# An unread full product in cycles without experts, values between the scores beside sorted pairs, and spread indirect transfers

**Profiler page.** One profiled execution on the slowest core, in us unless ns is written; L12 is line 12 of the kernel. 1 busy time (PEld: TensorE's weight loads), 2 busy tenths in 40 slices (PEclk: granted clock), 3 DMA queues, 4 the chain that ended last, 5 costly groups with the idle time before them and its releaser, 6 DMA issues.

```text
span 1326.5 us, 19943 instructions
## 1 busy us (share of the span) xinstructions
PE 1059.8 (80%) x6404; PEld 512.7 (39%) x6404; DVE 887.7 (67%) x1747; ACT 779.8 (59%) x1555; POOL 599.6 (45%) x982
## 2 busy tenths in 40 slices
PE   4667787788878888888888888888887689857886
PEld 2222233211322144444443444444434344545664
DVE  6857687765776567777775777777756550246986
ACT  2167685655565557777675657777756466533332
POOL 4524564000003235555466575555667755525221
PEclk9588698755675579999897879999978888979998
DMA  4426555510111123543342335434333333545653
GB/s 123 120 80 221 177 177 181 152 31 11 45 41 47 49 76 103 148 131 108 109 123 96 106 99 144 137 114 115 123 105 94 107 121 101 166 135 177 194 180 99
DMA packets 102334, 154.73 MB, mean 117 GB/s; under 512 B 16524, under 2 KB 65480, under 8 KB 102232
## 3 DMA queue, kind: packets, MB, share of 16 engines
q1 hardware_dynamic: 86200, 99.61, 24.7%
q0 software_dynamic: 16032, 53.86, 12.8%
HBM read 108.36 MB, written 44.54 MB: 115 GB/s over the span
## 4 chain that ended last, share of the span: by engine, by line
PE 49%; DVE 23%; POOL 8%; issue 7%; ACT 7%; DMA 5%; SPq 1%; DVEq 0%; POOLq 0%; ACTq 0%
PE ps L667 18%; PE ps L652 16%; DVE mxp L1051 16%; ACT probs L910 5%; DVE mid_lo L1290 3%; POOL xs_dram L1485 2%; PE ps L631 2%; PE ps L716 2%; DMA w<-w_dram,wrow 2%; PE ps L793 2%; PE ps L657 2%; DVE mid_hi L1289 1%; POOL got L1501 1%; PE ps L633 1%; PE ps L632 1%
## 5 line engine op out<-in xcount | busy, mean ns | idle before, releaser
L1051 DVE TENSOR_REDUCE mxp<-ps 128x1 f32<-128x512 f32 x1024 | 656.7, 685 | 282.6 <-PE ps L652 279.4
L910 ACT ACTIVATE probs<-ps 128x512 f32<-128x512 f32 x1024 | 555.9, 595 | 323.7 <-PE ps L657 321.9
L652 PE MATMUL ps<-K,Q 24*128 24x512 f32 x1024 | 302.0, 579 | 185.0 <-DVE mxp L1051 122.6
L667 PE MATMUL ps<-probs,V 128*32 128x512 f32 x2048 | 334.2, 731 | 0.0
L652 PEld LDWEIGHTS ps<-K,Q 24*128 24x128 f32 x1024 | 118.7, 213 | 522.4 <-DVE mxp L1051 424.6
L657 PE MATMUL ps<-Q,K 32*128 32x512 f32 x1024 | 297.3, 574 | 2.6 <-ACT probs L910 2.6
L910 ACT ACTIVATE mid<-ps,w 128x256 f32<-128x256 f32 (+1 forms) x244 | 130.2, 534 | 107.7 <-PE ps L633 54.2
L1422 POOL TENSOR_TENSOR mid_lo<-mid,mid_hi 128x256 fp32r<-128x256 f32 x162 | 118.0, 728 | 13.1
L1421 POOL CAST mid_hi<-mid 128x256 fp32r<-128x256 f32 x162 | 65.2, 403 | 123.2 <-ACT mid L910 123.0
L1409 POOL TENSOR_TENSOR mxb<-mx,beta_bc 128x16 f32<-128x16 f32 x32 | 7.2, 225 | 244.8 <-DVE mx L1059 244.7
L657 PEld LDWEIGHTS ps<-Q,K 32*128 32x128 f32 x1024 | 110.0, 208 | 17.3 <-ACT probs L910 8.5
(11 more groups left out here) (244 smaller groups left out, 1270.8 us busy)
## 6 DMA issues: line engine op xcount, KB each, us to landing
w<-w_dram SPq DMA_DIRECT2D x32, 516.0 KB, 3.8
K<-k_dram SPq DMA_DIRECT2D x128, 96.0 KB
w_dram<-w SPq DMA_DIRECT2D x16, 512.0 KB, 4.0
o_dram<-oT SPq DMA_DIRECT2D x32, 256.0 KB, 2.1
Q<-q_dram SPq DMA_DIRECT2D x128, 48.0 KB
xs<-xs_dram SPq DMA_DIRECT2D x45, 128.0 KB, 3.0
es_dram<-erow SPq DMA_DIRECT2D x45, 128.0 KB, 2.1
w_raw<-in_L_ffn_W SPq DMA_DIRECT2D x16, 256.0 KB, 4.1
```

The source lines that it names most:

```text
L652: mm(a_bank(("max", c, k, i)), Q[wm % BUFS][s, P * nt:P * (nt + 1)], K[wm % BUFS][s, HALF * mh:HALF * (mh + 1)], start=True, stop=True).th ...
L667: m = mm(ps[STRIP * j:STRIP * (j + 1), O_BANK, :], V[:, w // (2 * NG), at:at + STRIP], probs[:, c % 2, j, :], start=(mt == 0), stop=(mt == ...
L910: return act_fn(dst, b_bank(key)[part, cols] if src is None else src(b_bank(key)), func, **kw).then_inc(sig("b_drained"), 1)
L1051: red(mxp[:, wm % 2, i // 2, i % 2, 2 * k + j:2 * k + j + 1], a_bank(("max", c, k, j)), X, ALU.max).then_inc(sig("a_drained"), 1)
```

**Starting point.**

| | before |
|---|---|
| time, median of three | 1327.94 us (1318.28 to 1333.5) |
| the profiled execution: time, span | 1328.53 us, 1326.5 us |
| granted TensorE clock, mean | 0.832 |
| PE busy | 1059.8 us (80%) |
| VectorE (DVE) busy | 887.7 us (67%) |
| ScalarE (ACT) busy | 779.8 us (59%) |
| GpSimd (POOL) busy | 599.6 us (45%) |
| chain that ended last | PE 49%, DVE 23%, POOL 8%, issue 7%, ACT 7%, DMA 5% |

**Task.**

```python
mod = (_silu(L0_c) @ L0_wmod).reshape(L0_c.shape[0], 6, 1, -1)
sa, ca, ga, sb, cb, gb = (mod[:, 0], mod[:, 1], mod[:, 2], mod[:, 3], mod[:, 4], mod[:, 5])
...
h = _layernorm(x, axis=-1) * (1 + ca) + sa
x = x + ga * _L0_attn_ref(h, ...)
h = _layernorm(x, axis=-1) * (1 + cb) + sb
x = x + gb * _L0_ffn_ref(h, ...)

# in _L0_attn_ref
attn = jnp.einsum('bhnd,bhmd->bhnm', q, k) * (SCALE / TEMPERATURE)
attn = attn * alpha[None, :, None, None] + beta[None, :, None, None]
attn = jax.nn.softmax(attn, axis=-1) * gamma[None, :, None, None]
...
enhanced_v = v * (1.0 + ka)
out = jnp.einsum('bhnm,bhmd->bhnd', attn, enhanced_v)

# in _L0_ffn_ref
t = (x @ W_in + b_in).reshape(B * S, -1)
probs = jax.nn.softmax(t @ W_gate + b_gate, axis=-1)
topv, topi = jax.lax.top_k(probs, TOP_K)
topv = topv / jnp.sum(topv, axis=-1, keepdims=True)
route = jnp.zeros_like(probs).at[jnp.arange(t.shape[0])[:, None], topi].set(topv)
mid = jax.nn.relu(jnp.einsum('nd,edh->neh', t, W1) + b1)
eout = jnp.einsum('neh,ehd->ned', mid, W2) + b2
out = jnp.einsum('ne,ned->nd', route, eout).reshape(B, S, -1) @ W_out + b_out
```

**Modification.**

- `warm`: in each cycle from 0 to 255 that has neither an up nor a down product, TensorE also multiplies the identity (128x128) with 256 columns of `wmod`, in float32, into the bank of the down products. Nobody reads the result and nobody is told of it. Those cycles are 0 to 100, 152 to 164 and 216 to 228.
- The pairs of a sorted batch start one cycle later and run at 5 in 4 cycles in all three batches (before: 1 per cycle in two, 3 in 2 cycles in the third): cycles 101 to 148, 165 to 212 and 229 to 276. The dense pairs follow at one per cycle, 277 to 340, and the list ends 9 cycles later.
- In cycles with sorted pairs the products with V stand between the two quads, and the pairs come after; before, the first pair stood between the quads and the products with V came last. With dense pairs the old order stays.
- Scatters: two a cycle in place of three. Fetches of result rows: one a cycle in place of two, and VectorE adds them four cycles later, one a cycle.
- The last half (`h` = 7) has its second stage spread over 29 cycles by `R_LAST` instead of 17 by `R`; all users of `R` take `stage(h)`.

```diff
@@ -40,6 +40,7 @@
...
 MIDS = 6
+WARM = 256
@@ -54,9 +55,10 @@
...
 UPS = BLOCKS * CH
-SORT = dict(count=17, rank=19, slots=20, scatter=24, up=36)
+SORT = dict(count=17, rank=19, slots=20, scatter=24, up=37)
 X1S = 5
 GBUFS = 6
+ADD_AFTER = 4
@@ -78,8 +80,7 @@
...
 for b in range(SORTED):
-    pace = 2 if b < SORTED - 1 else 3
-    UP_AT += [batch_start(b) + SORT["up"] + 2 * i // pace for i in range(SBLOCKS * CH)]
+    UP_AT += [batch_start(b) + SORT["up"] + 4 * i // 5 for i in range(SBLOCKS * CH)]
 UP_AT += [UP_AT[-1] + 1 + i for i in range(UPS - len(UP_AT))]
@@ -122,6 +123,12 @@
...
+
+R_LAST = dict(load=1, invert=11, den=12, proj=14, moments=15, norm=17, turn=19, win=21, logits=22, gate=23, rturn=28, b2=29)
+
+
+def stage(h):
+    return R if h < HALVES - 1 else R_LAST
@@ -151,11 +158,15 @@
...
     for name in names:
-        EXTRA[half_start(h) + R[name]].append(("p_" + name, h))
+        EXTRA[half_start(h) + stage(h)[name]].append(("p_" + name, h))
     if h >= FIRST_DENSE:
...
+
+for c in range(CYCLES):
+    if not UPS_IN[c] and not DOWNS_IN[c]:
+        EXTRA[c].append(("warm",))
 for n in range(NS):
@@ -180,15 +191,11 @@
...
     second = [("up", f) for f in UPS_IN[c][1:]] + [("down", f) for f in DOWNS_IN[c][1:]]
-    now = [("quad", c, 0)] if scores else []
-    now += first if first and scores else values
-    if scores:
-        now.append(("quad", c, 1))
     if not scores:
-        return now + EXTRA[c] + first + second
-    now += second + EXTRA[c]
-    now += values if first else []
-    return now
+        return values + EXTRA[c] + first + second
+    if any(width(f // CH) > SLOT for _, f in first):
+        return [("quad", c, 0)] + first + [("quad", c, 1)] + second + EXTRA[c] + values
+    return [("quad", c, 0)] + values + [("quad", c, 1)] + first + second + EXTRA[c]
@@ -206,7 +213,7 @@
...
             A_AT[piece] = len(A_AT)
-        elif piece[0] not in ("pv", "down"):
+        elif piece[0] not in ("pv", "down", "warm"):
             B_AT[piece] = len(B_AT)
@@ -420,17 +427,17 @@
...
                 i = c - batch_start(b) - SORT["scatter"]
-                if 0 <= 3 * i < COLS:
-                    return b, range(3 * i, min(3 * i + 3, COLS))
+                if 0 <= 2 * i < COLS:
+                    return b, range(2 * i, 2 * i + 2)
             return None, ()
...
                 i = c - combine_start(b) - delay
-                if 0 <= i < NT:
-                    return b, i
-            return None, None
+                if 0 <= i < COLS:
+                    return b, i // 2, i % 2
+            return None, None, None
@@ -573,7 +580,7 @@
...
                         sp.dma_start(xg[:, :, :], a["L0_attn_x"][h // 2][HALF * (h % 2):HALF * (h % 2 + 1)].rearrange("(t p) c -> p t c", p=P)).then_inc(sig("xg_loaded"), 16)
-                    if r == R["load"]:
+                    if r == stage(h)["load"]:
                         for p in range(2):
@@ -891,6 +898,8 @@
...
                         down(piece[1])
+                    elif piece[0] == "warm":
+                        mm(bank(D_BANK)[:, 0:WARM], ident[:, :], wmod[:, 0:WARM], start=True, stop=True)
                     elif piece[0] == "xturn":
@@ -1257,22 +1266,17 @@
...
             def combine(c):
-                b, t = combine_step(c, 2)
+                b, t, k = combine_step(c, ADD_AFTER)
                 if b is None:
                     return
-                h = 2 * b + t // HT
+                h, i = 2 * b + t // HT, COLS * b + 2 * t + k
                 at = x1[:, h % X1S, t % HT, :]
...
                     dve.wait_ge(sig("x1b_ready"), h + 1)
-                for k in range(2):
-                    i = COLS * b + 2 * t + k
-                    dve.wait_ge(sig(f"got{i % GBUFS}"), 16 * (i // GBUFS + 1))
-                    m = stt(at, got[:, i % GBUFS, :], shares[:, b % 2, NT * k + t:NT * k + t + 1], at, ALU.mult, ALU.add)
-                    if k == 0:
-                        m.then_inc(sig("half_combined"), 1)
-                        dve.wait_ge(sig("half_combined"), NT * b + t + 1)
-                    else:
-                        m.then_inc(sig("combined"), 1)
+                if k == 1:
+                    dve.wait_ge(sig("half_combined"), NT * b + t + 1)
+                dve.wait_ge(sig(f"got{i % GBUFS}"), 16 * (i // GBUFS + 1))
+                stt(at, got[:, i % GBUFS, :], shares[:, b % 2, NT * k + t:NT * k + t + 1], at, ALU.mult, ALU.add).then_inc(sig("combined" if k else "half_combined"), 1)
@@ -1486,20 +1490,19 @@
...
             def fetch_rows(c):
-                b, t = combine_step(c)
+                b, t, k = combine_step(c)
                 if b is None:
                     return
-                if t == 0:
+                if t == 0 and k == 0:
                     last = first_block(b + 1)
...
                     pool.wait_ge(sig("es_stored1"), 16 * (last // 2))
-                for k in range(2):
-                    i = COLS * b + 2 * t + k
-                    if i >= GBUFS:
-                        o = i - GBUFS
-                        pool.wait_ge(sig("half_combined" if o % 2 == 0 else "combined"), o // 2 + 1)
-                    nc.gpsimd.indirect_dma_start(got[:, i % GBUFS, :], None, es_dram[b % 2][:, :],
-                                                 bass.IndirectOffsetOnAxis(slots[:, b % 2, NT * k + t:NT * k + t + 1], 0)).then_inc(sig(f"got{i % GBUFS}"), 16)
+                i = COLS * b + 2 * t + k
+                if i >= GBUFS:
+                    o = i - GBUFS
+                    pool.wait_ge(sig("combined" if o % 2 else "half_combined"), o // 2 + 1)
+                nc.gpsimd.indirect_dma_start(got[:, i % GBUFS, :], None, es_dram[b % 2][:, :],
+                                             bass.IndirectOffsetOnAxis(slots[:, b % 2, NT * k + t:NT * k + t + 1], 0)).then_inc(sig(f"got{i % GBUFS}"), 16)
@@ -1526,16 +1529,16 @@
...
                     tt(xg[:, :, :], xg[:, :, :], bproj_g[:, b, :].unsqueeze(1).broadcast_to([P, HT, C]), ALU.add).then_inc(sig("xg_ready"), 1)
-                if r == R["norm"]:
+                if r == stage(h)["norm"]:
                     pool.wait_ge(sig("var2"), HT * (h + 1))
...
                     tt(rstd2[:, :], rstd2[:, :], root[:, 0:HT], ALU.pow).then_inc(sig("std2"), 1)
-                if r == R["win"] + 1 and h >= FIRST_DENSE:
+                if r == stage(h)["win"] + 1 and h >= FIRST_DENSE:
                     pool.wait_ge(sig("b_drained"), B_AT["p_win", h] + 1)
...
                     tt(t_lo[:, i, :], t_raw[:, :], t_hi[:, i, :].bitcast(F32), ALU.subtract).then_inc(sig("t_split"), 1)
-                if r == R["win"] + 3:
+                if r == stage(h)["win"] + 3:
                     pool.wait_ge(sig("h2_normed"), HT * (h + 1))
...
```

More of the change, by code:

```diff
@@ L583, in _ @@
                         sp.dma_start(oc[:, :], o_h[:, 0:HD, :]).then_inc(sig("o_loaded"), 16)
-                    if r == R["rturn"] + 1 and h >= FIRST_DENSE:
+                    if r == stage(h)["rturn"] + 1 and h >= FIRST_DENSE:
                         sp.wait_ge(sig("b_drained"), B_AT["p_rturn", h] + 1)
@@ L587, in _ @@
                     if h < FIRST_DENSE:
-                        done = c == combine_start(h // 2) + 2 + 4 * (h % 2) + 4
+                        done = c == combine_start(h // 2) + ADD_AFTER + COLS // 2 * (h % 2 + 1)
                         if done:
@@ L1025, in _ @@
                         ka(piece)
-                    else:
+                    elif piece[0] != "warm":
                         second_stage(piece)
@@ L1031, in _ @@
                 for h in range(HALVES):
-                    if c == half_start(h) + R["gate"] + 1:
+                    if c == half_start(h) + stage(h)["gate"] + 1:
                         act.wait_ge(sig("logits_shifted"), h + 1)
@@ L1140, in second_steps @@
             def second_steps(h, r, gap):
-                if r == R["invert"] and gap == 1:
+                if r == stage(h)["invert"] and gap == 1:
                     dve.wait_ge(sig("sums_loaded"), 16 * (h + 1))
                     nc.vector.reciprocal(den[:, :], den[:, :]).then_inc(sig("sums_inverted"), 1)
-                if r == R["moments"]:
+                if r == stage(h)["moments"]:
                     if gap == 0:
@@ L1149, in second_steps @@
                         ch.did(nc.vector.bn_stats(st2[:, t, :], x1[:, h % X1S, t, :]))
-                if r == R["moments"] + 1 and gap == 0:
+                if r == stage(h)["moments"] + 1 and gap == 0:
                     need(dve, "h2_normed", HT * h)
@@ L1154, in second_steps @@
                         nc.vector.bn_aggr(mv2[:, t, :], st2[:, t, :]).then_inc(sig("var2"), 1)
-                if r == R["norm"] + 1:
+                if r == stage(h)["norm"] + 1:
                     if gap == 0:
@@ L1161, in second_steps @@
                         tsc(xn[:, t, :], x1[:, h % X1S, t, :], mv2[:, t, 0:1], rstd2[:, t:t + 1], ALU.subtract, ALU.mult).then_inc(sig("h2_normed"), 1)
```

(2 more changed lines are left out.)

**Forecast.** Slow cycles were taken as bound by the TensorE-VectorE exchange, with VectorE's floor at 2.74 us a cycle. Savings of 50 + 10 + 13 + 5 = 78 us, taken as 72, gave 1256 us, range 1218 to 1298.

**Outcome.** Change in run time: -8.7%.

The changed kernel takes 1215.26 us (median of four, 1201.78 to 1219.57) against 1330.72 us for the kernel before in the same session: a ratio of 0.913, 95% interval 0.9033 to 0.9227. The forecast was 1256 us with a range from 1218, so the gain of 115 us is larger than the 72 us forecast, and the time lies just under the range. The profiled execution took 1212.89 us, with a span of 1211.1 us.

What follows compares the result with a forecast made beforehand.

Steps and rivals of the forecast that it cites:

- the length of a cycle at the full clock, and the cycles counted: Attention without experts: the product lifts the clock, a cycle takes about 3.5 us, 0.6 us saved in some 85 cycles, 50 us.
- The price of the product: Cycles with the unread product: under 0.5 us a cycle, mostly in TensorE's idle time, already counted in the 3.5 us.
- The named way to the slow side: Clock stays near 0.64, product adds about 0.5 us to each of 127 cycles: 1345 us; slower by over 1%, chance 0.09.
- The schedule without the product: The forecast's terms beside the 50 us: 10 us at borders, 13 net for the third batch, 5 for the last half.
- Third batch: At 1.25 pairs a cycle, down from 1.5: 5.9 us a cycle becomes 4.6 over 28 cycles, saving about 30 us.
- Given back behind the attention: 8 pairs moved behind the attention, some 2 us each with weight waits, return 17 of the third batch's 30 us.
- the spread of the last half: Last half's spread second stage hides waits such as that of 4.72 us for the sums: 5 us saved.
- Batch borders: At 4.7 us a cycle, they lose part of their stalls to spread transfers, against denser pairs there: 10 us for both.
- The cut from 78 us to 72 us: Whole kernel: the summed saving of 78 us was lowered to 72 us because each term may fall short.

**Why the forecast had the direction and the mechanism right and the size too small.**

**The main cause of the gain is the unread product, by TensorE's clock.** Put alone on the kernel before, it takes the time from 1331.76 to 1249.71 us; taken out of the changed kernel, it leaves 1290.2 us where the changed kernel takes 1215.26. In the attention without experts the granted clock, a mixture of 1.2 and 2.4 GHz at 0.64 of full speed at 300 to 400 us, rises to 0.98, close to 2.4 GHz throughout, and the score products shrink from 689 to 495 ns. The kernel before already showed both levels without any product: its cycles 48 to 64 took 4.26 us each at 0.50, its cycles 24 to 32 took 3.11 us each at 1.00.

With the same product cut to 24 of 128 rows the kernel took 1294.33 us, as without a product. TensorE was then busy for the whole of cycles 48 to 64, and the clock stood at 0.50. So in these cycles the number of rows decides and the busy share does not. The Trainium skill, page "TensorE: Matmul & The Clock Gate", Part 1, says that the default state is throttled and that activity releases it, and puts this down to how busy TensorE has been. The trace agrees that added work releases it (0.64 before, 0.98 after); it does not agree that the busy share measures that work, with 100% busy at 0.50 over 24 rows and 91% busy at 1.00 over 128.

**The step that failed: the length of a cycle at the full clock, and the cycles counted.** The forecast took 3.5 us for a cycle without experts and 85 such cycles, 50 us in all. The product alone was worth 79.6 us in the traces. Two things were mis-sized.
- The cycle measured 3.13 us at 300 to 400 us, against 4.12 before; in the mean of cycles 8 to 96 it went from 4.05 (356.0 / 88) to 3.31 (291.5 / 88), a saving of 0.73 us and not 0.6, 64.5 us in all. VectorE needs 4 x 684 ns = 2.74 us a cycle, and its waits for TensorE were what could go: 24.5 us of 100 before, 6.2 after; in cycles 48 to 64, at the full clock throughout, a cycle takes 2.83 us. The forecast put the cycle three quarters of the way from this floor up to the 3.74 us of a cycle with experts, with no reading of what would keep it off the floor.
- The two long stretches with pairs are another 15.1 us shorter with the product alone (7.7 and 7.4), with the clock up from 0.93 and 0.95 to 0.98 and 1.00. The forecast had no term for it. The first part lies where the half clock of the cycles without experts reached 23 us into the next stretch; that the product caused the second part is not shown.

**The price of the product** was forecast as under 0.5 us a cycle, mostly inside TensorE's idle time. It occupies TensorE for 0.70 us a cycle (89.1 us over 127 cycles), more than forecast, and is nearly all hidden: 8 cycles at the full clock took 24.9 us without it and 25.6 with it, and over 24 rows, at half clock in both kernels, 16 cycles took 68.2 us with and without it. The named way to the slow side, a clock that stays down with 0.5 us more in each of 127 cycles, did not happen; where the clock did stay down, over 24 rows, the kernel was no slower than without a product.

**The schedule without the product** was forecast at 28 us: 10 at the batch borders, 30 in the third batch, 17 given back behind the attention, 5 for the last half. Timed without the product it is 41 us by the medians and 37 by the ratio of 0.9718, and the two traces that both have the product differ by 35.8 us. Two parts came close, the third batch by errors that cancel and the borders for a wrong reason.
- Third batch, 30 us forecast: cycles 224 to 256 went from 160.1 to 128.6 us, 31.5 us. The agreement is luck. The forecast went from 5.9 us a cycle, read where the batch was slowest, to 4.6, over 28 cycles, which is 36 us and not 30 (and 8 pairs at 2 us are 16 and not 17); the 32 cycles went from 5.0 to 4.0 us each. The slower pace causes 27.9 us of it: with the old pace of 3 pairs in 2 cycles the same cycles take 156.5 us.
- Given back behind the attention, 17 less 5 us forecast: 7.3 us measured. With the old pace in the third batch, so that 7 pairs fewer stand there, this part takes 179.2 us and not 186.9. How much of that is the pairs is open, as kernels with the pairs in the same place took 177.8 to 192.5 us for it. The 5 us for the spread of the last half do not show: with its pieces spread but the third batch at the old pace this part takes 179.2 us beside 179.6 before. A wait for the store of the last unit is still there, now ahead of the load of a block's tokens in SyncE's queue.
- Batch borders, 10 us forecast: 31.7 us came in at the two borders themselves (38.7 and 39.0 us to 23.0 each), where no pairs run any more, and 18.2 us went back in the denser stretches beside them (218.4 and 217.1 us with the product alone on the old schedule, 227.5 and 226.2 in the changed kernel), which nets 13.5 us. The forecast credited the spread transfers. With the transfers back at three scatters and two fetches a cycle the two borders take 28.3 and 27.6 us, but the kernel takes 1215.43 us: in all they are worth nothing measurable.
- The order of the pieces had no term at all in the forecast, and the denser pace needs it. With the first pair between the two quads (the groups of score products of a cycle) again and the products with V last, the changed kernel takes 1253.14 us, 27 us more by the ratios and 38 us more than the kernel with the old transfers, which was timed beside it; cycles 96 to 152 take 249.6 us and not 227.5, and VectorE waits 72.7 us and not 50.3 for score products in them. Its ratio of 0.933 is hardly under the 0.9408 of the product alone, so under the old order the rest of the new schedule gained about 1%, within the intervals of the two. That the six wide matmuls of an up and a down product between the quads delay the next score products fits this, but no run isolated it from the later place of the products with V.

The effects add: the ratios of 0.9408 with the product alone and 0.9718 with the rest alone are gains of 5.9 and 2.8%, together the 8.7% of the whole change. The cut from 78 us to 72 us, taken because terms may fall short, went the wrong way: the largest of them was short itself.

What stays open is how the gain of the order splits between its two moves, what the spread of the last half does alone, what the product over 24 rows does at the borders, and what sets the granted clock behind the attention, where the same pairs took 177.8 us at 0.92 and 186.9 us at 0.88.

**What to carry to other kernels.**

A stage in which TensorE is busy with thin products may run at half clock, as cycles 48 to 64 did here at 0.50: read the granted clock of each stage, and where it is low, price a full-width product that nobody reads against the whole slow-down of the stage, with the floor of the next engine as the new length. When sizing such a gain, read how long the other engine waits for TensorE in the stage, and count the neighbouring stages whose clock is under full speed too. A change of pace may need a change of order to pay, as the denser pace did here, so cost the order of a queue before crediting the transfers beside it. Where a part comes out as forecast, check its factors as well: the third batch did so from a wrong length before and a wrong length after. Compare a stretch of one trace with the same stretch of other executions before a few microseconds of it are given a cause.

**What the runs showed of the hardware that was not expected.**

- In the attention without experts full rows matter and busy time does not: a float32 product of 256 columns in each cycle over 128 rows took the clock of 300 to 400 us from 0.64 to 0.98, and over 24 rows left it at 0.64. In cycles 48 to 64 TensorE was busy 81% of the time without a product and 100% with the product over 24 rows, at 0.50 both times, and 91% at 1.00 with the product over 128 rows.
- With one such full product a cycle, 22.0 us of TensorE in 100 us, beside score products over 24 and 32 rows, the clock stood at 0.98.
- More work shortened the engine's own busy time: TensorE was busy 1022.3 us with 89.1 us of unread products, and 1059.8 us without them.
